# Linear attention in a hybrid network: when the second half's tokens are turned, and how the key and value banks are taken again

## The chip, the cores and the metric

The kernel runs on one core of a Trainium2 chip. A core has TensorE (PE in the rows; its weight loads are PEld), VectorE (DVE), ScalarE (ACT), GpSimd (POOL) and a sync engine (SP) that issues transfers. The metric is the device time of one execution in microseconds. Three runs of the kernel before took 209.59, 210.98 and 213.14 us, so the median is 210.98 us.

## The reference, cut to what matters

Six layers run one after the other on an input of 4 images x 256 tokens x 32 channels, each added to the stream: a deformable attention, a dynamic convolution, a causal attention, a mixture of experts, a linear attention with 16 heads, and a spectral filter. The change lies in the linear attention, which computes, on the normalised tokens:

```python
q = (x @ wq_w.T + wq_b).reshape(b, s, h, d)      # 16 heads x 32
k = (x @ wk_w.T + wk_b).reshape(b, s, h, d)
v = (x @ wv_w.T + wv_b).reshape(b, s, h, d)
q = jax.nn.elu(q) + 1.0
k = jax.nn.elu(k) + 1.0
...                                              # cos and sin of the position
kv_cos = jnp.einsum('bshx,bshz->bhxz', k_cos, v)
kv_sin = jnp.einsum('bshx,bshz->bhxz', k_sin, v)
qkv = jnp.einsum('bshx,bhxz->bshz', q_cos, kv_cos) + jnp.einsum('bshx,bhxz->bshz', q_sin, kv_sin)
denom = 1.0 / (jnp.einsum('bshd,bhd->bsh', q_cos, k_cos.sum(axis=1)) + ... + 1e-05)
o = qkv * denom[..., None]
return concat @ dense_w.T + dense_b
```

## The kernel before

Every engine has a program of its own, written out in order by hand, and engines wait for each other on counted steps (`v5`, `a5`, `t5` are the steps of VectorE, ScalarE and TensorE in the linear attention). An engine never passes over an instruction that waits.

The 1,024 tokens are 8 tiles of 128: tile `t` is image `t % 4`, half `t // 4` (256 tokens of an image are two halves). The normalised tokens `ln` hold 4 tiles of one half side by side, 128 x 128. `turned_rows` (L1843) transposes such a half on TensorE into a PSUM bank, and ScalarE's `rows_copied` (L857) copies it to `ln_rows`, where image b's 32 channels lie on partitions 32b to 32b+31. So the products of image b use one strip of 32 rows of the array, and those of the four images can run in the array side by side.

Each tile has a key product and a value product of 512 columns, and each product one PSUM bank of 512 numbers: `KBANK(t)` is `2t % 8`, `VBANK(t)` is `(2t+1) % 8` (L394). The eight banks hold the keys and values of tiles 0 to 3; tiles 4 to 7 take the same banks again. A bank is first given the bias (`tile_biases`, L1879: a product of 3 rows, bf16) and then the f32 product (`tile_products`, L1886). From the bank ScalarE makes `exp` of the keys (step `ek`, L874), VectorE makes the key features (`fk`, L1449), ScalarE copies the values times the cosine (`vc`, L651) and VectorE the values times the sine (`vs`, L1452). ScalarE and VectorE take the tiles in the order key 0, value 0, key 1, value 1 and so on; a bank is free when `fk` or `vs` of its tile is done.

TensorE's order before (L1893 to L1911): biases of keys 0 to 3 and values 0 to 2; the first half is turned into bank 7 (`turn0`); keys 0 to 3; bias of value 3; values 0 to 3; wait for `vs0`; the second half is turned into bank 1 (`turn1`), the bank that `vs0` frees; then the pairs of tiles (4, 5) and (6, 7), keys and then values, each after the `fk` or `vs` of both tiles whose banks it takes. ScalarE copies the second half's turned tokens (`rows1`) behind `ek3` (L876). Then `queries(0)` (L1913) fills banks 0 to 3 once `vs4` and `vs5` are done, `keys_values` (L1927) sums keys times values of groups 0 and 1 once `vs7` is done, and `queries(1)` takes the query banks again as VectorE's `query_features` (`fq0` to `fq3`, L1458) frees them.

`occupied` (L1559) issues products of `spare`, a tile of zeros (128 x 128 times 128 x 512, bf16), whose result nothing reads; the kernel has 113 of them at places where TensorE waits.

Of the kernel before, what the change touches and what calls it, by code (L numbers as in the profile page):

```python
# [22 lines left out]
P = 128  # L23
B, H, W, C = 4, 16, 16, 32
N = H * W
NH = N // P
T = B * NH
# [70 lines left out]
def hybrid(nc, x_ch, cst_d, front_d, pw_d, l1_d, attk_d, l2_d, moe_d, moeb_d, l3w_d, l3b_d, l3_d, turn_d, sigma_d, stu_d, toep_d, parity_d, out, DBG=()):  # L98
    with ExitStack() as ctx:  # L99
# [3 lines left out]
        def sem(name):  # L103
            return ctx.enter_context(nc.semaphore(name))
# [24 lines left out]
        c, f, p1, p2, p3 = columns(cst, CST), columns(front, FRONT), columns(l1, L1), columns(l2, L2), columns(l3, L3)  # L129
        ident = c["ident"]  # L130
# [53 lines left out]
        ln = sb("ln", [P, T * C])  # L184
# [23 lines left out]
        spare = sb("spare", [P, BANK], BF16)  # L208
# [8 lines left out]
        fk, vcs = arena[:, 0:4096], arena[:, 4096:4096 + T * HG * 4 * HCOLS]  # L217
# [40 lines left out]
        ln_rows = late2[:, 0:N]  # L258
# [5 lines left out]
        ps = ctx.enter_context(nc.psum_tensor("ps", [P, 8, BANK], F32))  # L264
# [35 lines left out]
        def unit_steps(u):  # L300
# [12 lines left out]
            if u >= 1:  # L313
# [4 lines left out]
        v1 = Steps(sem("vector_units"), " ".join(n for u in range(T) for n in unit_steps(u))  # L318
                   + f" logit{L - 1} peak{L - 1} keys{L} dots{L} mixed{L - 2} wdots{L} logit{L} peak{L} shift{L} part{L - 1} inv0 w4p{L} values{L} psum{L} inv1 mixed{L - 1} att0 mixed{L} att1")
# [15 lines left out]
                   + " ".join(f"fk{t} vs{t}" for t in range(T)) + " fq0 fq1 fq2 fq3 bias headz heads ks0 ksb0 fq4 fq5 fq6 fq7 ks1 ksb1 "  # L335
                   + "dcs deps dinv "
                   + " ".join(f"qn{i}" for i in range(8)) + " oc0 x50 oc1 x51")
        a5 = Steps(sem("scalar_linear"), "rows0 ek0 vc0 ek1 vc1 ek2 vc2 ek3 rows1 vc3 " + " ".join(f"ek{t} vc{t}" for t in range(4, T))
                   + " eq0 eq1 eq2 eq3 kv0 kv1 eq4 eq5 eq6 eq7 kv2 kv3")
        t5 = Steps(sem("tensor_linear"), "turn0 k0 k1 k2 k3 v0 v1 v2 v3 turn1 k4 k5 v4 v5 k6 k7 v6 v7"  # L340
                   + " q0 q1 q2 q3 kv0 kv1 q4 q5 q6 q7 kv2 kv3 den dsum "
                   + "ex0 ex1 ex2 ex3 ex4 ex5 ex6 ex7 out0 fold0 out1 fold1")

# [32 lines left out]
        def half_of(ap, q):  # L376

            return ap.rearrange("p (q n) -> p q n", q=2)[:, q, :]
# [268 lines left out]
        def _(act):  # L647
            act.dma_start(cst[:], cst_d).then_inc(d_cst, 16)

            def copy(out_ap, in_ap, steps, name, scale=1.0):  # L650
                nc.scalar.activation(out_ap, in_ap, ACT.Copy, scale=scale).then_inc(steps.sem, steps.step(name))  # L651
# [202 lines left out]
            act.wait_ge(t3.sem, t3["pt2"])  # L854
            copy(prob_t[:, 2 * 3 * P:3 * 3 * P], ps[:, 2, 0:3 * P], a3, "pt2")

            def rows_copied(t, a, q, bank):  # L857

                act.wait_ge(t.sem, t[f"turn{q}"])
                copy(half_of(ln_rows, q), ps[:, bank, 0:P], a, f"rows{q}")  # L860

            rows_copied(t4, a4, 0, 4)
            rows_copied(t4, a4, 1, 5)
# [7 lines left out]
            for t in range(T):  # L871
                h = t // B
                act.wait_ge(t5.sem, t5[f"k{t}"])
                nc.scalar.activation(fk[:, t * BANK:(t + 1) * BANK], ps[:, KBANK(t), :], ACT.Exp, bias=neg1[:])\  # L874
                    .then_inc(a5.sem, a5.step(f"ek{t}"))
                if t == 3:  # L876
                    rows_copied(t5, a5, 1, VBANK(0))
                act.wait_ge(t5.sem, t5[f"v{t}"])
                copy(vcv[:, t, :, :, 0:D], ps[:, VBANK(t), :].rearrange("p (g r n) -> p g r n", g=HG, r=4), a5, f"vc{t}",
                     c["cs"][:, 2 * h:2 * h + 1])  # L880
# [672 lines left out]
        def _(pe):  # L1553
            def mm(out_ap, lhsT, rhs, start=True, stop=True):
                return nc.tensor.matmul(out_ap, lhsT, rhs, start=start, stop=stop)  # L1555
# [284 lines left out]

                return mm(out_ap, ones[bias, 0:P], b, **kw)

            def turned_rows(v, t, q, bank):  # L1843

                pe.wait_ge(v.sem, v[f"ln{q}"])
                nc.tensor.transpose(ps[:, bank, 0:P], half_of(ln[:], q), ident).then_inc(t.sem, t.step(f"turn{q}"))  # L1846

            pe.wait_ge(g0.sem, g0["ones"])
            pe.wait_ge(d_moe_in, 4 * 16)
# [29 lines left out]
            def tile_biases(tiles, bank, w, **kw):  # L1879

                for t in tiles:
                    bias = BIAS[t % B]
                    ins = biased(ps[:, bank(t), :], bias, lin_b[bias, w], **kw)
                return ins

            def tile_products(name, tiles, bank, w, **kw):  # L1886

                for t in tiles:
                    b, rows = IMAGES[t % B]
                    mm(ps[:, bank(t), :], half_of(ln_rows, t // B)[rows, :], lin_w[rows, w], **kw)\  # L1890
                        .then_inc(t5.sem, t5.step(f"{name}{t}"))
# [5 lines left out]
            turned_rows(v5, t5, 0, 7)  # L1897
            pe.wait_ge(a5.sem, a5["rows0"])
            tile_products("k", range(B), KBANK, WK, start=False)
            tile_biases([B - 1], VBANK, WV, stop=False)  # L1900
            tile_products("v", range(B), VBANK, WV, start=False)
            pe.wait_ge(v5.sem, v5["vs0"])
            turned_rows(v5, t5, 1, VBANK(0))
            for pair in ((4, 5), (6, 7)):
                for name, bank, w, freed in (("k", KBANK, WK, "fk"), ("v", VBANK, WV, "vs")):
                    pe.wait_ge(v5.sem, v5[f"{freed}{pair[1] - 4}"])
                    if name == "v" and pair[0] == 4:
                        pe.wait_ge(a5.sem, a5["rows1"])
                    tile_biases(pair, bank, w, stop=False)
                    pe.wait_ge(a5.sem, a5["rows1"])  # L1910
                    tile_products(name, pair, bank, w, start=False)  # L1911

            def queries(pair):  # L1913

# [331 lines left out]
```

## Time and profile before

| | |
|---|---|
| median of three runs | 210.98 us (209.59 to 213.14) |
| profiled execution: its own time, its span | 210.59 us, 208.8 us |
| TensorE busy (matmuls) | 181.3 us, 87% of the span |
| VectorE busy | 152.4 us, 73% |
| ScalarE busy | 98.1 us, 47% |
| GpSimd busy | 39.2 us, 19% |
| mean granted clock of TensorE | 0.959 of full speed |
| chain that ended last | PE 65%, DVE 18%, ACT 6%, issue 4% |

The span runs from the first to the last instruction. A clock of 1.00 is 2.4 GHz and 0.50 is 1.2 GHz; a mean between them is a stretch with both. In a timeline, `x` is the number of instructions merged in a row, and the brackets tell the engine's idle time before it and what ended it. An f32 product of 512 columns is two matmul records. Ends of matmuls are modelled, so the start of whoever waits for one tells better when it was done.

### The profile page before, as it was taken

How to read it: one execution, taken by the hardware profiler on the slowest of the kernel's cores; microseconds unless marked ns; L12 is line 12 of the kernel's file. 1: busy time of each engine (PE TensorE's matmuls, PEld its weight loads, DVE VectorE, ACT ScalarE, POOL GpSimd, SP SyncE). 2: the span in 40 equal slices, each digit the busy share in tenths (PEclk: the TensorE clock that was granted, in tenths of full speed). 3: DMA queues.
4: the chain of work that ended last, by engine and by line, in shares of the span. 5: the costliest groups of instructions: out<-in, count | busy, mean ns of one | idle time of the engine just before them, and what ended most of it. 6: DMA issues, size and time to landing. Idle time of an engine off the chain costs nothing.

```text
span 208.8 us, 6984 instructions
## 1 busy us (share of the span) xinstructions
PE 181.3 (87%) x3052; PEld 132.1 (63%) x3052; DVE 152.4 (73%) x340; ACT 98.1 (47%) x242; POOL 39.2 (19%) x57
## 2 busy tenths in 40 slices
PE   7899989979898999975798898598499969978994
PEld 2677759979897989722345683254146827655872
DVE  2789997989999999869785266784848757647201
ACT  3743998679876867610204250300948610016200
POOL 5971000031440440440101103042000000120000
PEclk9999999999999999999999999969855899999999
DMA  6830346635743610000053130001200082000000
GB/s 182 301 116 2 66 179 184 188 130 191 207 135 123 199 33 6 5 0 5 13 172 102 39 101 0 0 5 38 75 13 3 5 180 38 3 0 3 0 3 25
DMA packets 9203, 16.03 MB, mean 77 GB/s; under 512 B 2536, under 2 KB 3912, under 8 KB 9044
## 3 DMA queue, kind: packets, MB, share of 16 engines
q1 hardware_dynamic: 9028, 15.28, 24.9%
q8 instruction: 24, 0.39, 0.8%
q10 hardware_dynamic: 144, 0.30, 0.4%
q14 instruction: 7, 0.06, 0.1%
HBM read 15.15 MB, written 0.42 MB: 75 GB/s over the span
## 4 chain that ended last, share of the span: by engine, by line
PE 65%; DVE 18%; ACT 6%; issue 4%; POOL 2%; DMA 2%; POOLq 1%; DVEq 0%
PE ps L1555 63%; POOL rstd L588 2%; DMA cst<-in_cst 2%; ACT arena L651 2%; DVE att L1134 1%; DVE stu_fq L1458 1%; ACT onehot L853 1%; DVE arena L460 1%; ACT table L651 1%; ACT arena L874 1%; DVE onehot L1084 1%; DVE arena L1539 1%; DVE arena L1064 1%; DVE table L1070 1%; POOLq L99 1%
## 5 line engine op out<-in xcount | busy, mean ns | idle before, releaser
L1555 PE MATMUL ps<-table,onehot 128*128 128x64 bf16 x1728 | 51.9, 193 | 3.3 <-issue 2.3
L1555 PEld LDWEIGHTS ps<-table,onehot 128*128 128x128 bf16 x1728 | 51.0, 98 | 4.5 <-issue 4.2
L1555 PE MATMUL ps<-spare 128*128 128x512 bf16 x113 | 33.5, 424 | 7.5 <-DVE rexp L1374 2.3
L735 ACT ACTIVATE arena<-ps 128x512 f32<-128x512 f32 (+1 forms) x40 | 21.4, 553 | 12.0 <-PE ps L1555 11.9
L460 POOL TENSOR_TENSOR arena<-arena,w4p 128x288 f32<-128x288 f32 x21 | 16.2, 800 | 55.2 <-DVE arena L460 55.1
L1555 PEld LDWEIGHTS ps<-spare 128*128 128x128 bf16 x113 | 10.5, 108 | 22.8 <-issue 5.4
L1555 PE MATMUL ps<-arena 128*32 128x66 f32 (+6 forms) x388 | 22.2, 279 | 0.2 <-DVE arena L1335 0.2
L651 ACT ACTIVATE arena<-ps 128x512 f32<-128x512 f32 (+4 forms) x17 | 7.3, 465 | 31.0 <-PE ps L1555 25.5
L1555 PEld LDWEIGHTS ps<-arena 128*32 128x32 f32 (+3 forms) x388 | 18.4, 148 | 4.3 <-issue 1.6
L588 POOL TENSOR_TENSOR rstd<-lvar,cst 128x4 f32<-128x4 f32 (+1 forms) x7 | 7.8, 1109 | 68.0 <-DVE lvar L953 56.5
L1084 DVE TENSOR_SCALAR onehot<-indexb,cst 128x2304 bf16<-128x2304 bf16 (+1 forms) x24 | 17.7, 771 | 0.0
L445 DVE TENSOR_TENSOR arena<-arena,q_tok 128x1152 f32<-128x1152 f32 x8 | 10.8, 1356 | 2.3 <-ACT arena L735 2.3
L651 ACT ACTIVATE indexb<-ps 128x128 f32<-128x128 f32 (+1 forms) x9 | 2.9, 330 | 20.5 <-PE ps L1846 17.2
L1110 DVE TENSOR_REDUCE dots<-arena 128x144 f32<-128x1152 f32 x8 | 10.8, 1347 | 0.1
L1134 DVE TENSOR_REDUCE att<-arena 128x32 f32<-128x1152 f32 x7 | 9.4, 1342 | 0.0
L1555 PE MATMUL ps<-onehot,indexb 32*128 32x512 f32 x32 | 7.7, 845 | 1.7 <-ACT indexb L651 1.7
L1547 DVE SCALAR_TENSOR_TENSOR table<-ps,window,arena 128x128 f32<-128x128 f32 x2 | 0.6, 346 | 11.3 <-PE ps L1555 11.3
L798 ACT ACTIVATE onehot<-onehot,pos 128x1152 bf16<-128x1152 bf16 x7 | 8.8, 1251 | 0.0
L749 ACT ACTIVATE pexp<-logit,peak 128x9 f32<-128x9 f32 x28 | 8.1, 301 | 0.4 <-DVE peak L1128 0.4
L1555 PE MATMUL ps<-qkv_pad,arena 128*128 128x256 f32 x34 | 8.1, 381 | 0.0
L1449 DVE SCALAR_TENSOR_TENSOR arena<-arena,ps 128x512 f32<-128x512 f32 x8 | 5.4, 680 | 2.9 <-ACT arena L874 2.9
L1452 DVE TENSOR_SCALAR arena<-ps,cst 128x512 f32<-128x512 f32 x8 | 6.0, 747 | 1.6 <-ACT arena L651 1.6
(281 smaller groups left out, 308.9 us busy)
## 6 DMA issues: line engine op xcount, KB each, us to landing
indexb<-index_rows SPq DMA_DIRECT2D x20, 288.0 KB, 3.4
stu_fq<-index_rows SPq DMA_DIRECT2D x8, 288.0 KB, 3.5
arena<-in_toep SPq DMA_DIRECT2D x2, 514.0 KB, 5.9
l<-in_l SPq DMA_DIRECT2D x1, 646.5 KB
stu_fq<-in_stu SPq DMA_DIRECT2D x1, 560.0 KB, 3.9
onehot<-in_l3w SPq DMA_DIRECT2D x1, 512.0 KB
table<-stu_mixed SPq DMA_DIRECT2D x4, 128.0 KB, 2.2
l<-in_l SPq DMA_DIRECT2D x1, 384.0 KB, 6.8
```

The lines of the kernel that those rows point to most:

```text
L445: return engine.tensor_tensor(out=prod_k.rearrange("p (g n d) -> p g n d", g=G, d=HC), in0=samples(u, 0).rearrange("p (g s) (n d) -> p g ( ...
L460: ins = engine.tensor_tensor(out=prod_v[u % 2].rearrange("p (g d s n) -> p g d s n", g=G, d=HC, s=K2)[:, g], in0=samples(u, 1).rearrange(" ...
L588: nc.gpsimd.tensor_tensor(out=out_ap, in0=in_ap, in1=exponent, op=ALU.pow).then_inc(g0.sem, g0.step(name))
L651: nc.scalar.activation(out_ap, in_ap, ACT.Copy, scale=scale).then_inc(steps.sem, steps.step(name))
L735: nc.scalar.activation(gv[:, b % 2, :, at:at + count, :], ps[:, SB[n % len(SB)], 0:count * SLOT].rearrange("p (s a d) -> p a s d", s=count ...
L749: ins = nc.scalar.activation(pexp[:, g * K2:(g + 1) * K2], logit[:, g * K2:(g + 1) * K2], ACT.Exp, scale=-1.0, bias=peak[:, g:g + 1], accu ...
L798: nc.scalar.activation(ohv[:, u % 2, 1, J - OWN:, :], ohv[:, u % 2, 1, J - OWN:, :], ACT.Relu, bias=pos1[:], scale=-1.0).then_inc(s_os, 1)
L1084: ins = nv.tensor_scalar(ohv[:, u % 2, q, js, :], ixb[u % 3][:, js, :], c["pidx"][:, q:q + 1], None, ALU.is_equal)
L1110: nv.reduce_sum(dots[:], prod_k.rearrange("p (n d) -> p n d", d=HC), axis=AX.X)\
L1134: nv.reduce_sum(tokhb(att[:])[:, h, b, :], prod_v[u % 2].rearrange("p (n k) -> p n k", k=4 * K2), axis=AX.X)\
L1452: nv.tensor_scalar(vcv[:, t, :, :, D:2 * D], ps[:, VBANK(t), :].rearrange("p (g r n) -> p g r n", g=HG, r=4), c["cs"][:, 2 * h + 1:2 * h + ...
L1555: return nc.tensor.matmul(out_ap, lhsT, rhs, start=start, stop=stop)
```

## The change

The two places in which rows move are on TensorE and on ScalarE, both in the linear attention. TensorE, before, from the turning of the first half (`ln`) to the first of the query products; `onehot,ones` is a bias (the name `onehot` is the memory that holds the weights by then), `onehot,indexb` a key or value product, `spare` a product of zeros:

```order
 L1846 MATMUL ps<-cst,ln 128x128 [waits vector_linear]
 L1555 MATMUL ps<-onehot,indexb 128x512 [waits scalar_linear]
 L1555 MATMUL ps<-onehot,indexb 128x512 x3
 L1555 MATMUL ps<-onehot,ones 128x512
 L1555 MATMUL ps<-onehot,indexb 128x512 x4
 L1846 MATMUL ps<-cst,ln 128x128 [waits vector_linear]
 L1555 MATMUL ps<-onehot,ones 128x512 [waits vector_linear]
 L1555 MATMUL ps<-onehot,ones 128x512
 L1555 MATMUL ps<-onehot,indexb 128x512 [waits scalar_linear]
 L1555 MATMUL ps<-onehot,indexb 128x512
```

The same place after the change, up to the biases of values 4 and 5:

```order
 L1846 MATMUL ps<-cst,ln 128x128 [waits vector_linear]
 L1555 MATMUL ps<-onehot,indexb 128x512 [waits scalar_linear]
 L1555 MATMUL ps<-onehot,indexb 128x512 x3
 L1846 MATMUL ps<-cst,ln 128x128 [waits vector_linear]
 L1555 MATMUL ps<-onehot,indexb 128x512 x3
 L1555 MATMUL ps<-onehot,ones 128x512 [waits scalar_linear]
 L1555 MATMUL ps<-onehot,indexb 128x512
 L1555 MATMUL ps<-onehot,ones 128x512 [waits vector_linear]
 L1555 MATMUL ps<-spare 128x512 x4
 L1555 MATMUL ps<-onehot,ones 128x512 [waits vector_linear]
 L1555 MATMUL ps<-onehot,indexb 128x512 x2
 L1555 MATMUL ps<-onehot,ones 128x512 [waits vector_linear] x2
```

The second turning stands ahead of values 0 to 2 now; value 3 waits for ScalarE's copy; and the bias of key 4 and four products of zeros stand between the waits for the two banks of keys 4 and 5.

ScalarE, from the copy of the first half's tokens; `indexb<-ps` is `rows0` or `rows1`, L874 is `ek`, `arena<-ps,cst` is `vc`:

```order
 L651 ACTIVATE indexb<-ps 128x128 [waits tensor_linear]
 L874 ACTIVATE arena<-ps,neg 128x512 [waits tensor_linear]
+L651 ACTIVATE indexb<-ps 128x128 [waits tensor_linear]
 L651 ACTIVATE arena<-ps,cst 128x16x32 [waits tensor_linear]
 L874 ACTIVATE arena<-ps,neg 128x512 [waits tensor_linear]
...
 L651 ACTIVATE arena<-ps,cst 128x16x32 [waits tensor_linear]
 L874 ACTIVATE arena<-ps,neg 128x512 [waits tensor_linear]
-L651 ACTIVATE indexb<-ps 128x128 [waits tensor_linear]
 L651 ACTIVATE arena<-ps,cst 128x16x32 [waits tensor_linear]
 L874 ACTIVATE arena<-ps,neg 128x512 [waits tensor_linear]
```

The copy `rows1` moves from behind `ek3` to behind `ek0`, ahead of `vc0`. VectorE's and SP's orders are unchanged.

In the code: `turn1` goes into columns 128 to 255 of bank 7, which is also the bank of value 3, so value 3 comes after `rows1`. For tiles 4 to 7 each bank's bias is issued when that bank alone is free; for keys 4 and 5 four zero products, for keys 6 and 7 two, are added to the first bank (its bias is in it, and they add zero) ahead of the wait for the second. The products of a pair follow both biases. Three lists of steps follow suit.

```diff
-        a5 = Steps(sem("scalar_linear"), "rows0 ek0 vc0 ek1 vc1 ek2 vc2 ek3 rows1 vc3 " + " ".join(f"ek{t} vc{t}" for t in range(4, T))
+        a5 = Steps(sem("scalar_linear"), "rows0 ek0 rows1 vc0 ek1 vc1 ek2 vc2 ek3 vc3 " + " ".join(f"ek{t} vc{t}" for t in range(4, T))
...
-        t5 = Steps(sem("tensor_linear"), "turn0 k0 k1 k2 k3 v0 v1 v2 v3 turn1 k4 k5 v4 v5 k6 k7 v6 v7"
+        t5 = Steps(sem("tensor_linear"), "turn0 k0 k1 k2 k3 turn1 v0 v1 v2 v3 k4 k5 v4 v5 k6 k7 v6 v7"
...
-            def rows_copied(t, a, q, bank):
+            def rows_copied(t, a, q, bank, at=0):
...
-                copy(half_of(ln_rows, q), ps[:, bank, 0:P], a, f"rows{q}")
+                copy(half_of(ln_rows, q), ps[:, bank, at:at + P], a, f"rows{q}")
...
-                if t == 3:
-                    rows_copied(t5, a5, 1, VBANK(0))
+                if t == 0:
+                    rows_copied(t5, a5, 1, 7, P)
...
-            def turned_rows(v, t, q, bank):
+            def turned_rows(v, t, q, bank, at=0):
...
-                nc.tensor.transpose(ps[:, bank, 0:P], half_of(ln[:], q), ident).then_inc(t.sem, t.step(f"turn{q}"))
+                nc.tensor.transpose(ps[:, bank, at:at + P], half_of(ln[:], q), ident).then_inc(t.sem, t.step(f"turn{q}"))
...
             tile_products("k", range(B), KBANK, WK, start=False)
+            turned_rows(v5, t5, 1, 7, P)
+            tile_products("v", range(B - 1), VBANK, WV, start=False)
+            pe.wait_ge(a5.sem, a5["rows1"])
             tile_biases([B - 1], VBANK, WV, stop=False)
-            tile_products("v", range(B), VBANK, WV, start=False)
-            pe.wait_ge(v5.sem, v5["vs0"])
-            turned_rows(v5, t5, 1, VBANK(0))
-            for pair in ((4, 5), (6, 7)):
-                for name, bank, w, freed in (("k", KBANK, WK, "fk"), ("v", VBANK, WV, "vs")):
-                    pe.wait_ge(v5.sem, v5[f"{freed}{pair[1] - 4}"])
-                    if name == "v" and pair[0] == 4:
-                        pe.wait_ge(a5.sem, a5["rows1"])
-                    tile_biases(pair, bank, w, stop=False)
-                    pe.wait_ge(a5.sem, a5["rows1"])
-                    tile_products(name, pair, bank, w, start=False)
+            tile_products("v", [B - 1], VBANK, WV, start=False)
+            for first, second in ((4, 5), (6, 7)):
+                for name, bank, w, freed, spares in (("k", KBANK, WK, "fk", 4 if first == 4 else 2), ("v", VBANK, WV, "vs", 0)):
+                    pe.wait_ge(v5.sem, v5[f"{freed}{first - 4}"])
+                    tile_biases([first], bank, w, stop=False)
+                    for _ in range(spares):
+                        mm(ps[:, bank(first), :], spare[:, 0:P], spare[:], start=False, stop=False)
+                    pe.wait_ge(v5.sem, v5[f"{freed}{second - 4}"])
+                    tile_biases([second], bank, w, stop=False)
+                    tile_products(name, (first, second), bank, w, start=False)
```

## Rows read from the trace of the kernel before

**Rows 1.** Chain that ended last, 125 to 175 us: start us, us, what.
```profile
150.52 0.18 ACT indexb L651
150.74 4.26 PE ps L1555 x16
...
160.28 4.66 PE ps L1555 x147
164.94 0.69 ACT stu_fq L888
```

**Rows 2.** Stretches: start:end us, busy us (count) of PE, PEld, DVE, ACT, POOL; PEclk; DMA.
```profile
135.00:140.00 5.00, 5.00 (x17) 2.07 (x16) 4.56 (x11) 0.00 (x0) 1.91 (x1) 0.66 0.02 5
146.00:148.00 2.00, 1.15 (x13) 0.28 (x5) 1.02 (x2) 1.75 (x3) 0.00 (x0) 1.00 0.30 77
148.00:150.00 2.00, 0.72 (x3) 0.23 (x3) 2.00 (x4) 2.00 (x5) 0.00 (x0) 0.84 0.30 75
155.00:156.00 1.00, 1.00 (x4) 0.00 (x0) 0.29 (x1) 1.00 (x2) 0.00 (x0) 0.50 0.00 0
162.00:164.00 2.00, 2.00 (x84) 1.87 (x80) 1.89 (x6) 1.12 (x3) 0.00 (x0) 0.74 0.00 0
168.00:172.00 4.00, 2.65 (x36) 1.12 (x36) 1.86 (x6) 0.66 (x2) 0.00 (x0) 1.00 1.00 218
```

**Rows 3.** Timeline of PE, linear attention: start us, us, what [idle before].
```profile
143.30 0.39 PE L1555 MATMUL ps<-onehot,ones 3*128 3x512 bf16 x3
143.63 0.82 PE L1555 MATMUL ps<-spare 128*128 128x512 bf16 x3
144.29 0.27 PE L1846 MATMUL ps<-cst,ln 128*128 128x128 f32 x1
...
145.91 0.38 PE L1555 MATMUL ps<-onehot,ones 3*128 3x512 bf16 x1
...
150.74 2.08 PE L1555 MATMUL ps<-onehot,indexb 32*128 32x512 f32 x4 [1.29 <-ACT indexb L651]
...
153.02 1.08 PE L1555 MATMUL ps<-onehot,indexb 32*128 32x512 f32 x4
...
160.28 3.33 PE L1555 MATMUL ps<-arena 128*32 128x66 f32 x128
163.54 0.71 PE L1555 MATMUL ps<-indexb,onehot 32*128 32x256 f32 x8
164.84 2.05 PE L1555 MATMUL ps<-arena 128*32 128x66 f32 x128
```

**Rows 4.** Timeline of ACT, the same stretch.
```profile
146.94 0.69 ACT L651 ACTIVATE arena<-ps,cst 128x512 f32<-128x512 f32 x1 [0.17 <-PE ps L1555]
...
150.53 0.73 ACT L651 ACTIVATE arena<-ps,cst 128x512 f32<-128x512 f32 x1
152.85 0.69 ACT L874 ACTIVATE arena<-ps,neg 128x512 f32<-128x512 f32 x1 [1.58 <-PE ps L1555]
154.98 0.69 ACT L651 ACTIVATE arena<-ps,cst 128x512 f32<-128x512 f32 x1 [1.45 <-PE ps L1555]
...
160.12 2.42 ACT L888 ACTIVATE stu_fq<-ps,neg 128x512 f32<-128x512 f32 x4 [0.97 <-PE ps L1555]
```

**Rows 5.** Timeline of DVE, the same stretch.
```profile
147.66 0.75 DVE L1452 TENSOR_SCALAR arena<-ps,cst 128x512 f32<-128x512 f32 x1 [0.17 <-ACT arena L651]
148.33 0.68 DVE L1449 SCALAR_TENSOR_TENSOR arena<-arena,ps 128x512 f32<-128x512 f32 x1
...
151.44 0.74 DVE L1452 TENSOR_SCALAR arena<-ps,cst 128x512 f32<-128x512 f32 x1
...
156.97 0.75 DVE L1452 TENSOR_SCALAR arena<-ps,cst 128x512 f32<-128x512 f32 x1
...
159.48 0.74 DVE L1452 TENSOR_SCALAR arena<-ps,cst 128x512 f32<-128x512 f32 x1
160.84 2.48 DVE L1458 SCALAR_TENSOR_TENSOR stu_fq<-stu_fq,ps 128x512 f32<-128x512 f32 x4 [0.61 <-ACT stu_fq L888]
```

## The prediction
> **What bounds the kernel now.** I read the chain of waits first: around the change it runs over ScalarE up to the copy `rows1` at 150.52, then 4.26 us over TensorE without a break, and from 160.28 another 4.66 us of TensorE [rows 1]. Then the stretches, for the clock. In 146 to 150 TensorE is busy 1.15 and 0.72 us of 2 each; the mean clock of the second stretch, 0.84, means that it fell from 2.4 to 1.2 GHz at about 149.4 (0.16 / 0.5 x 2 = 0.64 us at the lower level). It is back at about 163 (0.26 / 0.5 x 2 = 1.04 us of 162 to 164) [rows 2]. So for 13.6 us products run at half speed, and these are the key and value products of tiles 4 to 7, both batches of queries in part, and the sums of keys times values. Then the timelines of the three engines: TensorE stands idle 1.29 us for `rows1` [rows 3], which itself stands behind seven evictions on ScalarE; when keys 4 and 5 come, slowly, ScalarE has waited 1.58 us for them and again 1.45 us for values 4 [rows 4]. VectorE paces everything else: `vs0` to `vs3` are six starts in 3.78 us, 0.63 us each, and `vs7` to the first `fq` is a wait again [rows 5]; ScalarE's evictions take (150.53 - 146.94 - 0.18) / 6 = 0.57 us each [rows 1, 4], so it could keep ahead of VectorE.
>
> **The turning moved ahead of the values (a loss first).** `turn1` lasts 0.27 us like `turn0` [rows 3]. It uses the whole array between products on strips of 32 rows. The row of three biases side by side at 143.30 and the zeros behind them at 143.63 price a change: a product of 512 columns streams in (144.29 - 143.63) / 3 = 0.22 us, so 0.1 us is left [rows 3]. Two changes and the turning are 0.4 to 0.5 us, nothing at best if they fit under ScalarE's `ek0`; I take 0.4. Values 0 began about 145.9, with the bias issued right behind them [rows 3], so `vc0` goes from 146.94 to 147.34 and `vs0` from 147.66 to 148.06. `rows1` runs behind `ek0`, while ScalarE waits for values 0 anyway, so it costs nothing there; without that cover it costs its 0.18 us.
> The Trainium skill, TensorEngine Tiling (Array Packing), Key Properties, says that changing the tiling mode drains the TensorE, which speaks against turning and zeros in between; if each change also waited for a product's tail (0.39 - 0.22 = 0.17 us), the sum below would be about 207.2 in place of 207.1. The trace agrees with some drain, at 0.1 us a change.
>
> **The wait for `rows1` (removed).** `vc3` stands at 150.53 + 0.4 - 0.18 = 150.75 and `ek4` can follow at 151.32, if keys 4 are there. They need `fk1`, which ends at 148.33 + 0.4 + 0.68 = 149.41 [rows 5]. At the lower clock keys 4 and 5 take 2.08 us (150.74 to 152.82) [rows 3], values 4 and 5 with their biases 154.98 - 152.85 = 2.13 us [rows 4]; at the full clock half, 1.04 and 1.07. So keys come at 150.5 (wanted 151.3), values at 151.6 (wanted 151.9). Keys 6 and 7 need `fk3` at 151.9, and come at 153.0 (wanted 153.6), values 7 at 154.1 (wanted 154.2). At the full clock ScalarE and VectorE never stop.
>
> **The zero products.** Six of 0.22 us. The four stand in the wait between `fk0` and `fk1`: values 3 end about 148.2 (ready once `rows1` is copied at 147), the zeros at 149.1, `fk1` at 149.4, so they cost nothing. The two for keys 6 end about 152.0 against `fk3` at 151.9: 0.1 us, under the 0.6 us that keys 6 have to spare. At the lower clock they take 0.44 us each and cover nothing (first rival). What they are to keep is the clock: TensorE would be busy some 3.1 of the 4 us from 146 to 150, where it was 1.87 when the clock fell, and about 6 of the 8 us after. In 168 to 172 it was busy 2.65 of 4 and the clock stayed at 1.00 [rows 2]. I take it as kept. Banks taken singly let the biases go earlier; they are 0.22 us beside other work, so nothing.
>
> **The sum.** VectorE runs from `vs0` on without a stop: `vs3` at 151.44 + 0.4 = 151.84, eight starts later `vs7` at 156.88, over at 157.62 in place of 160.22: 2.6 us gained. What is late next: `queries(0)` needs `vs5`, now 151.84 + 4 x 0.63 + 0.75 = 155.1. From `vs5` to the first `eq` it took 160.12 - 157.72 = 2.40 us slow; the second batch took 164.94 - 163.54 = 1.40 us at the full clock [rows 1, 3 to 5]. So `eq0` starts at 156.5 and VectorE finds it done when `vs7` is issued: `fq0` at 157.5, `fq3` over 2.48 us later, 160.0, where it was 163.3. The sums of groups 0 and 1 start at 157.65 and take the 2.05 us of groups 2 and 3 in place of 3.33 [rows 3]: 159.7. The second queries then wait for `fq3` and end 1.40 us later, 161.4, where `eq4` started at 164.94: **3.5 us gained**. Behind that the clock was full already and no step waits for a fixed time (the filter's transfer is issued by `kv3`, and moves along), so the gain goes through. The profiled execution took 210.59 us, 0.39 below the median of the runs shown: 210.59 - 3.5 = **207.1 us**.
>
> **Rivals.**
> 1. *The clock falls all the same, and the zeros stand in the way.* Against the change: at 155 to 156 TensorE was busy all the time with products on two strips, and the clock stayed at 0.50 [rows 2]. Before, products of tiles 6 and 7 run on the other two strips beside values 4 and 5: four records at 153.02, while `vc4` only starts at 154.98 [rows 3, 4]. Zeros take the whole array, so keys 6 would come behind values 5. Slow throughout: keys 149.45 + 2.08, values + 2.13 = 153.7, zeros and bias 1.3, keys 157.1, values 159.2; then `vc6`, `ek7`, `vc7` 0.57 us apart and `vs7` behind them, over at 161.8 in place of 160.2: 210.59 + 1.6 = 212.2 us, slower than before. It decides once values 6 come later than the 154.2 at which ScalarE wants them. For the forecast stands that the clock came back while TensorE ran the spare zeros of 135 to 140 [rows 2]. Chance 0.12.
>  The Trainium skill, TensorE: Matmul & The Clock Gate, Part 3 (The mechanism), says that a weight load goes ahead of a running product only where the two use different row groups. The trace agrees: the records at 153.02 begin within the values of 4 and 5.
> 2. *The clock holds until the queries and falls in the gap ahead of `vs7`* (queries done 156.5, sums from 157.65). Then the sums end at 157.65 + 3.33 = 161.0 and the queries 2.40 later, 163.4: only 1.5 us gained, 209.1 us. For it: the first fall, too, came where TensorE waited for VectorE. Against: this gap is 1.15 us, where TensorE idled 1.29 us for `rows1` alone and had been little busy before. Chance 0.12.
> 3. *The stretch 135 to 140, which the change doesn't touch, keeps its clock in the executions timed.* The mean there was 0.66, so 3.4 us at half speed [rows 2]; at full speed the same work takes up to 1.7 us less: 205.4 us. The runs of the kernel before differ by 3.5 us, so something of this kind differs among them. Chance 0.16.
>
> **Range and chances.** The forecast has 0.60; its own range is 206.0 to 208.2 (the 0.4 us of the turning between nothing and 0.7, and some hand-overs of 0.1). The range of 205.0 to 210.6 takes in rivals 2 and 3, and leaves out the first and a tail below. A measurement of this kernel can tell about 2% from no change, 4.2 us, and the border is 206.8: a little over a third of the forecast case and all of the third rival lie below it, so faster 0.40; rival 2, most of rival 1 and the rest of the forecast are same, 0.57; slower by 2% (over 215.2) needs rival 1 with the lower clock lasting through the second sums, 0.03.
>
> **What would show it.** Clock 1.00 through 144 to 164; `rows1` behind `ek0` and no TensorE idle time on it; ScalarE with no wait of over 0.2 us between `ek1` and `vc7`; `vs0` 0.4 us later; VectorE's sixteen steps 0.63 us apart, `vs7` over near 157.6; `fq3` to `eq4` 1.4 us. A clock of 0.50 in 150 to 158 would mean rival 1, in 158 to 161 alone rival 2. The forecast would also be wrong if VectorE's start were later by much more than 0.4 us, since each tenth there goes through to `vs7`.

## The result: 1.1% faster, and the profile after

The changed kernel takes 209.12 us (median of 20 runs, 207.36 to 212.71), the kernel before 211.83 (20 runs beside them, 209.59 to 213.14). The ratio is 0.9891 with an interval of 0.9862 to 0.9919: a gain of 2.3 us, 1.7 to 2.9 by the interval, 2.7 by the medians. The forecast had 3.5 us and 207.1, with 206.0 to 208.2 as its own range.

The profiled execution of the changed kernel is a slow one, 212.70 us, because TensorE's clock fell ahead of the linear attention; it can be read from that stage on. Two lines of its page, the busy tenths of TensorE and its clock in 40 slices of 5.3 us:

```profile
PE   7799989899899999975898989959996978978994
PEclk9999999999999999999559998788999999999999
```

The clock is full from the 29th slice to the end. Its stretches (start:end us, busy us and count of PE, PEld, DVE, ACT, POOL; PEclk; DMA share and GB/s):

```profile
99.98:110.22 10.24, 9.32 (x25) 3.60 (x24) 6.60 (x32) 1.52 (x6) 0.55 (x1) 0.50 0.32 95
130.70:134.11 3.41, 3.41 (x9) 1.15 (x8) 3.14 (x11) 0.00 (x0) 1.03 (x2) 0.50 0.00 0
140.94:144.36 3.42, 3.42 (x10) 1.23 (x9) 3.27 (x5) 0.00 (x0) 1.49 (x1) 0.50 0.03 7
144.36:149.30 4.94, 4.56 (x33) 2.80 (x31) 3.00 (x12) 0.00 (x0) 1.33 (x2) 1.00 0.05 14
149.30:166.43 17.13, 14.72 (x226) 8.17 (x224) 13.91 (x26) 13.20 (x24) 0.73 (x1) 1.00 0.16 35
```

The first three rows are the falls ahead of the stage, 17.1 us together. The last row is the stage: from the first turning (`turn0`) to the fifth exponential of the queries (`eq4`), at 2.4 GHz throughout. In the kernel before the same two events are 20.65 us apart (144.29 to 164.94), 13.65 of them at 1.2 GHz [rows 1 to 3]. The three engines in the stage (start us, us, engine, line, what, and in brackets the idle time before it with its releaser), TensorE first:

```profile
149.31 0.27 PE L1846 MATMUL ps<-cst,ln 128*128 128x128 f32 x1
...
151.03 0.33 PE L1846 MATMUL ps<-cst,ln 128*128 128x128 f32 x1
...
153.20 1.04 PE L1555 MATMUL ps<-spare 128*128 128x512 bf16 x4
154.57 0.39 PE L1555 MATMUL ps<-onehot,ones 3*128 3x512 bf16 x1 [0.33 <-DVE arena L1449]
...
156.82 0.60 PE L1555 MATMUL ps<-spare 128*128 128x512 bf16 x2
157.36 0.39 PE L1555 MATMUL ps<-onehot,ones 3*128 3x512 bf16 x1
...
162.76 2.05 PE L1555 MATMUL ps<-arena 128*32 128x66 f32 x128 [1.16 <-DVE arena L1452]
...
170.24 1.60 PE L1555 MATMUL ps<-stu_fq,onehot 128*32 128x256 f32 x16 [0.64 <-DVE onehot L1479]
```

ScalarE:

```profile
151.70 0.27 ACT L651 ACTIVATE indexb<-ps 128x128 f32<-128x128 f32 x1
152.44 0.69 ACT L651 ACTIVATE arena<-ps,cst 128x512 f32<-128x512 f32 x1 [0.48 <-PE ps L1555]
...
156.45 0.73 ACT L874 ACTIVATE arena<-ps,neg 128x512 f32<-128x512 f32 x1
...
161.55 2.42 ACT L888 ACTIVATE stu_fq<-ps,neg 128x512 f32<-128x512 f32 x4
...
166.44 2.43 ACT L888 ACTIVATE stu_fq<-ps,neg 128x512 f32<-128x512 f32 x4 [1.18 <-PE ps L1555]
```

VectorE:

```profile
153.17 0.75 DVE L1452 TENSOR_SCALAR arena<-ps,cst 128x512 f32<-128x512 f32 x1 [0.65 <-ACT arena L651]
...
161.97 0.74 DVE L1452 TENSOR_SCALAR arena<-ps,cst 128x512 f32<-128x512 f32 x1
162.63 2.47 DVE L1458 SCALAR_TENSOR_TENSOR stu_fq<-stu_fq,ps 128x512 f32<-128x512 f32 x4
...
171.96 0.42 DVE L1492 TENSOR_TENSOR onehot<-ps,onehot 128x256 f32<-128x256 f32 x1 [1.78 <-PE ps L1555]
```

`rows1` at 151.70 follows `ek0` at once. `ek4` at 156.45 has no wait. VectorE's steps run from `vs0` at 153.17 to `vs7` over at 162.71 without a gap. TensorE waits for VectorE alone, 0.33, 0.55 and 1.16 us, but for 0.37 us ahead of the keys, where it waits for `rows0` as before. The table sets the prediction's times against these; each is counted from its own `turn0`, which takes out what happened ahead of the stage.

| us behind `turn0` | before | predicted | after |
|---|---|---|---|
| `vs0` starts | 3.38 | 3.77 | 3.85 |
| `ek4` starts | 8.56 | 7.03 | 7.14 |
| `vs7` over | 15.94 | 13.33 | 13.40 |
| first `eq` starts | 15.83 | 12.21 | 12.24 |
| `fq3` over | 19.03 | 15.71 | 15.78 |
| `eq4` starts | 20.65 | 17.11 | 17.12 |

So the stage gave 3.53 us, where 3.5 had been forecast. From `eq4` to the end of VectorE's last step it is 42.20 us, against 41.70 before: 0.50 us went at 170.24, where the last 16 products of the denominators (`denom` of the reference, with which the queries' result is divided) took 1.60 us instead of 1.07, and VectorE waited 1.78 us for them at 171.96. The execution as a whole was nevertheless 2.1 us longer than that of the kernel before. What follows asks two things: which part of the change gave the 3.53 us, and why the medians moved by 2.3 to 2.7 only.

### The profile page after: what moved, and what is told of

Its sections match the earlier page's. It is cut to its first block, busy times and chain, and to the rows that moved or that the text cites. A ratio compares the mean times of both kernels' runs of the same rounds, so it can differ in the third digit from the quotient of the medians.

```text
span 210.8 us, 6994 instructions
## 1 busy us (share of the span) xinstructions
PE 184.1 (87%) x3058; PEld 133.3 (63%) x3058; DVE 152.1 (72%) x340; ACT 97.9 (46%) x242; POOL 39.3 (19%) x57
## 4 chain that ended last, share of the span: by engine, by line
PE 66%; DVE 19%; ACT 5%; issue 4%; DMA 2%; POOL 2%; POOLq 1%; DVEq 0%
PE ps L1555 64%; DVE arena L1452 3%; DVE arena L1449 2%; DMA cst<-in_cst 2%; POOL rstd L588 2%; DVE att L1134 1%; DVE stu_fq L1458 1%; ACT onehot L853 1%; DVE arena L460 1%; ACT table L651 1%; DVE onehot L1084 1%; ACT arena L651 1%; DVE arena L1539 1%; DVE arena L1064 1%; DVE table L1070 1%
## 5 line engine op out<-in xcount | busy, mean ns | idle before, releaser
L1555 PE MATMUL ps<-spare 128*128 128x512 bf16 x119 | 38.8, 467 | 6.8 <-ACT onehot L651 2.3
L1555 PEld LDWEIGHTS ps<-spare 128*128 128x128 bf16 x119 | 12.5, 116 | 25.7 <-issue 10.7
L735 ACT ACTIVATE arena<-ps 128x512 f32<-128x512 f32 (+1 forms) x40 | 21.3, 553 | 13.7 <-PE ps L1555 13.6
L1555 PE MATMUL ps<-arena 128*32 128x66 f32 (+6 forms) x388 | 21.1, 255 | 1.3 <-DVE arena L1452 1.2
L1555 PEld LDWEIGHTS ps<-arena 128*32 128x32 f32 (+3 forms) x388 | 17.2, 130 | 5.2 <-issue 1.6
L1555 PEld LDWEIGHTS ps<-qkv_pad,arena 128*128 128x128 f32 x34 | 6.2, 189 | 0.9
```

The source lines that it names most:

```text
L735: nc.scalar.activation(gv[:, b % 2, :, at:at + count, :], ps[:, SB[n % len(SB)], 0:count * SLOT].rearrange("p (s a d) -> p a s d", s=count ...
```

## The experiments: which part gives the gain

**Without the zeros, and the earlier turning alone.** The first kernel is the changed one without its six zero products; the second keeps the earlier turning alone, with the key banks taken in pairs as before.

```diff
# e1
-  spares in (("k", KBANK, WK, "fk", 4 if first == 4 else 2), ("v", VBANK, WV, "vs", 0)):
+  spares in (("k", KBANK, WK, "fk", 0), ("v", VBANK, WV, "vs", 0)):
# e2: the loop over (4, 5) and (6, 7) again as
+  for pair in ((4, 5), (6, 7)):
+      for name, bank, w, freed in (("k", KBANK, WK, "fk"), ("v", VBANK, WV, "vs")):
+          pe.wait_ge(v5.sem, v5[f"{freed}{pair[1] - 4}"])
+          tile_biases(pair, bank, w, stop=False)
+          tile_products(name, pair, bank, w, start=False)
```

> The changed kernel without its six products of zeros. Theory A (the zeros hold the clock through the stage): without them the clock falls to 0.50 somewhere in the 14 us behind the first turning, the stretch from the first turning to the first exp of the second query batch grows from the 17.1 us of the changed kernel by 1 to 3 us, and the median is 1 to 3 us above that of the changed kernel (210 to 212 us). Theory B (the earlier turning alone keeps TensorE busy enough; the zeros are not needed): clock 1.00 and 17.1 us in that stretch, the same time as the changed kernel (209.1 us) within 0.5 us.

> The changed kernel's turning and copy of the second half, but banks waited for in pairs as before and no zeros. If the wait for the copied tokens was the whole cause of the low clock and of the idle TensorE, this is as fast as the changed kernel (209.1 us). If taking banks singly and filling the wait is what counts, it is 1 to 3 us slower, like the kernel without zeros; a difference between the two of under 0.5 us says that taking the banks singly is worth nothing by itself.

Measured: 211.58 us without zeros, ratio 0.9993 (0.9944 to 1.0041), and 211.60, ratio 0.9993 (0.9941 to 1.0046), for the turning alone. Neither differs from the kernel before by more than the runs can tell. The stretch at the lower clock without the zeros (e1):

```profile
151.72:161.96 10.24, 9.79 (x161) 7.56 (x162) 8.64 (x16) 7.04 (x12) 0.00 (x0) 0.50 0.01 2
```

TensorE's keys 6 and 7 in the timeline of e1:

```profile
151.60 2.23 PE L1555 MATMUL ps<-onehot,indexb 32*128 32x512 f32 x4
```

ScalarE's eviction of values 6 there:

```profile
155.75 0.69 ACT L651 ACTIVATE arena<-ps,cst 128x512 f32<-128x512 f32 x1 [1.45 <-PE ps L1555]
```

The clock falls at 151.72, 7.9 us behind `turn0`; keys 6 and 7, just begun, take 2.23 us where they took 1.25 in the changed kernel, and ScalarE waits 1.45 us for values 6. The stages take 19.68 and 19.80 us. The wait for `rows1` is gone in both, and that alone is worth nothing that these runs can tell: the time goes into slow products. A profile of the order before whose clock falls at the same place says the same: in e15, below, it falls 7.90 us behind `turn0`, 7.89 in e1, it is low for 10.24 us in both, and the stages take 19.63 and 19.68 us. `vs7` is over 14.65 us behind `turn0` with single banks and 14.98 with pairs, so single banks are worth some 0.3 us there at most, by one profile of each.

**The zeros alone.** The order of the kernel before, with nine zero products where TensorE waits.

```diff
# e6
+  pe.wait_ge(v5.sem, v5["fk0"])
+  occupied(4, KBANK(4))
   pe.wait_ge(v5.sem, v5["vs0"])
   turned_rows(v5, t5, 1, VBANK(0))
   ...
   tile_biases(pair, bank, w, stop=False)
+  if name == "k" and pair[0] == 4:
+      for _ in range(5):
+          mm(ps[:, bank(4), :], spare[:, 0:P], spare[:], start=False, stop=False)
```

> The kernel before with its own order (second half turned behind values 3, copied behind ek3, banks taken in pairs) and nine products of zeros in its waits: four behind fk0 in the bank of key 4, five on top of the biases of keys 4 and 5 while TensorE waits for rows1. Theory Z (the zeros, by holding the clock, make nearly all of the gain; kernels with the earlier turning and without zeros took the time of the kernel before): clock 1.00 in the stage, first turning to fifth exp of the queries 18.0 to 18.6 us, 1.5 to 2.5 us below the kernel before in the median. Theory T (both parts are needed, since the wait for rows1 lets the clock fall whatever fills it): a lower clock in the stage and within 0.5 us of the kernel before.

Measured: 210.86 us, ratio 0.9967 (0.9923 to 1.0011). Two stretches of e6:

```profile
151.00:158.54 7.54, 6.11 (x49) 2.79 (x51) 6.71 (x12) 6.52 (x13) 0.00 (x0) 1.00 0.14 34
158.54:165.37 6.83, 6.22 (x158) 4.93 (x154) 5.43 (x12) 3.90 (x8) 0.00 (x0) 0.50 0.01 4
```

The first sums of e6, on TensorE's timeline:

```profile
160.38 3.75 PE L1555 MATMUL ps<-arena 128*32 128x66 f32 x128 [0.61 <-DVE arena L1452]
```

The clock holds through the keys and values, and `vs7` is over at 13.93, near the 13.40 of the changed kernel. It falls at 158.54 instead, while the queries run behind two waits of TensorE for VectorE (0.60 and 0.56 us), and the sums of groups 0 and 1 take 3.75 us in place of 2.05. This is much like the prediction's second rival, seen in this kernel but not in the changed one: the fall comes in the queries, one wait ahead of the gap that the rival named, and the cost is the rival's: `eq4` stands at 19.67, 2.55 us behind the changed kernel, of which 0.53 are there at `vs7` already, and 2.0 were named. So these nine zeros hold the clock through the keys and values, but not to the end of the stage, and the six of the change do so with the earlier turning. That no placing of zeros would do without the turning is not shown: none was tried in the waits of the queries.

The Trainium skill, TensorE: Matmul & The Clock Gate, section A second HAM failure mode: psum-queue depth-cycling, tells of a kernel whose short idle times between groups of products made the clock go down and up again. The rows above agree in so far as the fall at 158.54 comes behind short waits, with TensorE busy 6.11 of the 7.54 us ahead of it; in the changed kernel it was busy 6.66 us in the same stretch behind `turn0` (153.91 to 161.45), and the clock stayed at 1.00.

**The turning behind values 0 to 2.** This undoes the 0.47 us by which `vs0` comes later; it also has the zeros ahead of the stage that are told next.

```diff
# e7, against e3
-  turned_rows(v5, t5, 1, 7, P)
   tile_products("v", range(B - 1), VBANK, WV, start=False)
+  turned_rows(v5, t5, 1, 7, P)
# and rows_copied(t5, a5, 1, 7, P) behind vc0, where it was behind ek0
```

> The changed kernel with the further zeros ahead of the stage, and the second half turned behind values 0 to 2 (ahead of value 3 alone) and copied behind vc0 instead of ahead of it. If the turning ahead of the values is what delays VectorE (vs0 at 3.85 us behind the first turning in place of 3.38), vs0 comes back to 3.4 us, vs7 is over at 13.0 us in place of 13.4, and the median is 0.4 us below the same kernel with the turning ahead (208.1): 207.7 us. If VectorE's pace then waits for value 3 or for key 4 instead, 208.1 us as before.

Measured: 207.74 us, ratio 0.9858 (0.98 to 0.9916); e3, below, has 0.9846. `vs0` is back at 3.38, but `vs7` is over at 13.48. ScalarE's timeline in e7:

```profile
151.90 0.69 ACT L651 ACTIVATE arena<-ps,cst 128x512 f32<-128x512 f32 x1 [0.39 <-PE ps L1556]
...
154.70 0.69 ACT L651 ACTIVATE arena<-ps,cst 128x512 f32<-128x512 f32 x1 [0.37 <-PE ps L1556]
```

It now waits 0.39 us for values 4 and 0.37 for values 6, which it didn't in the changed kernel, and so VectorE gives back what it gained at the start. The 0.47 us were the price of the earlier turning at one end; taken there, they are paid at the other. The median is the 207.7 us that were expected, but not for the expected reason, as `vs7` was to be over at 13.0: against e3 the ratio shows no gain, and the number is luck.

## The experiments: where the rest of the gain is

**Zeros ahead of the stage.** 14 zero products around the end of the first attention and 18 short ones behind the experts, in the changed kernel (e3) and in the kernel before (e4), so that the clock falls less often ahead of the stage.

```diff
+  occupied(4, 6)
   occupied_after(v1, ("inv0", 3), bank=6)
   weights_prepared("linear low")
+  occupied(5, 6)
   ...  # between and behind the turns of the attention
+  occupied(3, 6)
+  occupied(2, 6)
   ...  # behind the experts; VectorE's read of their banks waits for these
+  pe.wait_ge(v4.sem, v4["rlog0"])
+  for _ in range(18):
+      ins = mm(ps[:, 0, BANK // 2 + 16:], spare[:, 0:P], spare[:, 0:BANK // 2 - 16])
+  ins.then_inc(t4.sem, t4.step("zeros"))
```

> The changed kernel with further products of zeros ahead of the linear attention (14 of 512 columns around the end of the first attention, 18 of 248 columns behind the experts' products), so that the clock should not fall in 94 to 100 and in 132 to 136, where TensorE idles in both kernels. Expected: clock 1.00 from 90 us to the end, 2 to 4 us less than the changed kernel: 205 to 207 us, and less spread between runs.

> The kernel before with the same further zeros ahead of the linear attention. With the falls ahead of the stage taken away in both, the difference to the changed kernel with them is the stage's own. Theory 1 (the profiled execution of before was a costly one in this stage, and in others the clock falls later or comes back sooner): 2.2 to 2.8 us slower than the changed kernel with the zeros ahead. Theory 2 (the stage gains 3.5 us in all executions, and the changed kernel gives 1 us back outside it): 3.3 to 3.7 us slower.

Measured: 208.12 us for e3, ratio 0.9846 (0.9787 to 0.9905), and 209.99 for e4, ratio 0.9918 (0.9877 to 0.9959). Both beat the kernel before, and e3 and e7 have the lowest ratios of this study. In the profile of e3 the clock is at 1.00 from 72 us on, as expected, but the time stays above the 205 to 207 us that were expected. The change is worth 1.9 us between e4 and e3, less than either theory had (2.2 to 2.8, or 3.3 to 3.7), though the profiles have the stage 3.6 us apart: in that of e4 the clock is low for 13.65 us of the stage, and the stage takes 21.27 us; in e3 it is 17.65, 0.5 us more than in the changed kernel, because TensorE stood still in the second queries with nothing that released it, 0.23 us by the modelled ends and 0.50 from the start of the product before (timeline of e3):

```profile
161.79 0.71 PE L1556 MATMUL ps<-indexb,onehot 32*128 32x256 f32 x8 [0.23 <-issue]
```

**Both kernels again.** One more profile of each, unchanged.

> The kernel before once more, for a second profile of the same program. Theory 1 (its stage costs differ with where the clock falls and returns): the stretch from the first turning to the fifth exp of the queries differs from the 20.65 us of the first profile by 0.5 us or more, and the part behind it is 41.7 us. Theory 2 (the stage costs the same in every execution, and the differences lie elsewhere): 20.6 us within 0.2.

> The changed kernel once more. Both theories: 17.1 us from the first turning to the fifth exp of the queries at clock 1.00. The 0.5 us that its first profile lost in the denominators' products, where no semaphore was waited for, is there again (42.2 us behind the fifth exp, or 17.6 us before it) if it is a standstill of TensorE's instruction supply behind the fast sums; 17.1 and 41.7 us if it was chance.

Measured: the kernel before took 210.88 us, its stage 20.65 and the rest 41.71; the changed one took 208.47, its stage 17.12 and the rest 41.70. The stage repeats to the hundredth in both. The 0.5 us of the denominators don't: there was no such standstill this time. `turn0` came at 144.48 before and at 145.69 after, though nothing ahead of it is changed; in the second case the clock was low for 6.8 us ahead of it, in the first for 3.4.

**The stage shifted.** Two to ten zero products ahead of the experts' sum move the stage against the clock: e10 and e12 have five of them, e11 and e13 ten, e14 to e17 two, three, six and eight, all on the kernel before except e12 and e13.

```diff
   pe.wait_ge(g0.sem, g0["gated"])
+  occupied(5, 4)
   expert = gated[:, NV * E * C:].rearrange("p (t e c) -> p e t c", e=E, c=C)
```

> The kernel before with five products of zeros, 128x512 each, ahead of the experts' sum: the stage of the linear attention comes about 1.1 us later in the execution, and nothing in it is changed. The question is why the two kernels differ by 2.3 to 2.7 us in their medians where the stage alone gave 3.53 us. Theory 1: the low stretch of the clock falls at times that don't follow the kernel's work, so what the stage of the kernel before loses depends on when it begins, and both profiles of it (20.65 us from the first turning to the fifth exponential of the queries) caught it at the same, costly place. Then the stage takes another time here, 17.5 to 20.2 us, with the clock low for another part of it. Theory 2: the order of the work fixes it, and the rest of the gain is lost elsewhere: 20.65 us within 0.2 again, with the clock low for 13.65 us.

> The same with ten such products, so that the stage comes about 2.1 us later than in the kernel before. Theory 1: a stage that differs from 20.65 us and from that with five products, 17.5 to 20.2 us. Theory 2: 20.65 us within 0.2.

> The changed kernel with the same five products ahead of the experts' sum. Its zeros stand where TensorE waited, so both theories expect the clock to stay full through the stage wherever it begins: 17.12 us, or 17.6 with a standstill of TensorE that nothing releases. By theory 1 the two changed kernels then differ from the two kernels before, taken together, by less than 3.5 us in the stage. A fall of the clock in the stage would speak against both.

> The changed kernel with ten such products: 17.12 us, or 17.6 with a standstill, by both theories; the mean of the stage over both shifts stands against that of the kernel before as above.

> The kernel before with two products of zeros, 128x512, ahead of the experts' sum, some 0.4 us. In its four profiles so far the clock was low for 13.65 us in the stage, begun 5.09, 5.11, 5.11 or 6.45 us behind the first turning, and the stage took 20.65 to 21.25 us. Theory 1: other beginnings are possible, between 3.7 and 5.0 us or 7.1 and 8.4 us behind the turning, and there the clock is back sooner: 10.24 us at the lower level and a stage of 18 to 19.8 us. Theory 2: the stage loses the same wherever the clock falls, 13.65 us at the lower level and 20.6 to 21.3 us, and the gain is lost ahead of the stage or behind it.

> The same with three products, some 0.6 us. Theory 1: a stage of 18 to 19.8 us if the clock falls between 3.7 and 5.0 or 7.1 and 8.4 us behind the turning. Theory 2: 20.6 to 21.3 us.

> The same with six products, some 1.3 us, and the same numbers: theory 1 has 18 to 19.8 us where the clock falls between 3.7 and 5.0 or 7.1 and 8.4 us behind the turning, theory 2 has 20.6 to 21.3 us wherever it falls.

> The same with eight products, some 1.7 us, and the same numbers. If all four stages lie at 20.6 to 21.3 us, theory 1 has no ground left in eight executions.

All profiles of the two orders, with the clock's fall counted from `turn0`; only the zeros ahead differ. "Low for" is the time at the lower clock in the stage, and "rest" runs from `eq4` to the end of VectorE's last step:

| | clock falls at | low for | stage | rest |
|---|---|---|---|---|
| before; e8; e11 | 5.09; 5.11; 5.11 | 13.65 | 20.65 | 41.70; 41.71; 41.70 |
| e14 | 4.77 | 13.65 | 20.49 | 41.69 |
| e16 | 6.00 | 13.65 | 21.06 | 41.70 |
| e10 | 6.45 | 13.65 | 21.25 | 41.70 |
| e4 | 6.96 | 13.65 | 21.27 | 41.70 |
| e17 | 7.10 | 10.24 | 19.76 | 41.70 |
| e15 | 7.90 | 10.24 | 19.63 | 41.70 |
| after; e9; e12; e13 | not in the stage | 0 | 17.12 | 42.20; 41.70; 41.95; 41.86 |
| e3 | not in the stage | 0 | 17.65 | 41.72 |

The stretch at the lower clock in e15:

```profile
155.54:165.78 10.24, 10.20 (x166) 6.27 (x158) 8.14 (x15) 7.26 (x13) 0.00 (x0) 0.50 0.01 2
```

The same in e17:

```profile
156.17:166.41 10.24, 10.20 (x118) 5.76 (x116) 7.39 (x13) 6.96 (x12) 0.00 (x0) 0.50 0.03 9
```

Of the first four shifts e11 gave the 20.65 us of theory 2 and e10, at 21.25, the number of neither; e12 and e13 kept the 17.12 us that both theories had. Where the fall comes 7.1 to 7.9 us behind `turn0`, the lower clock ends sooner and the stage takes 19.7 us: theory 1 had these beginnings and this size. Its other place, 3.7 to 5.0 us, missed: e14 began at 4.77 and lost 13.65 us like the rest. So the order of the kernel before loses 2.5 to 4.1 us in the stage. Over nine executions it takes 20.60 us on average, the changed order 17.23 over five, with the standstill of e3: 3.37 us. That is a cause of spread, but it takes only 0.16 us off the 3.53; theory 2 is right about most of what is missing, which is not in the stage. The shifted kernels stand here for other executions of the kernel before; its own two profiles both have 20.65, and that its runs spread in the same way is not shown.

Behind the stage the changed order loses 0.19 us on average (41.89 against 41.70), by standstills of TensorE in the denominators, which nothing releases. On TensorE's timeline of e12:

```profile
168.48 1.27 PE L1555 MATMUL ps<-stu_fq,onehot 128*32 128x256 f32 x17 [0.94 <-issue]
```

And of e13:

```profile
169.62 1.50 PE L1555 MATMUL ps<-stu_fq,onehot 128*32 128x256 f32 x22 [0.66 <-issue]
```

Only a part of each counts, 0.25 and 0.16 us, since TensorE would have waited there for VectorE in any case. Of the nine profiles of the order before one has such a standstill, e11, where the weight loads stop for 0.43 us at 172.33; it lies ahead of a wait for VectorE and costs nothing. Whether the change makes them likelier or this is chance, so few profiles can't tell.

Ahead of the stage the code of the two kernels is the same, so I take it that their executions differ there by luck. Each run lists its mean clock and its span, and (1 - clock) / 0.5 x span is its time at the lower clock: 19.8 us on average over 49 runs of the kernel before, 8.0 over the 20 of the changed one. A straight line through these runs gives 0.30 us of time for a us at the lower clock before, 0.27 after. The nine profiles of the order before are low for 12.9 us on average in the stage, so by estimate some 6.9 us lie ahead of it, against 8.0 after: 1.1 x 0.27 = 0.3 us to the disadvantage of the changed kernel's runs.

The account: 3.37 (stage) - 0.19 (behind it) - 0.3 (ahead of it) = 2.9 us, where the means of the twenty runs of each differ by 211.60 - 209.44 = 2.2 and the medians by 2.7. It lies at the upper end of the ratio's interval, 1.7 to 2.9. What is left, 0.2 to 0.7 us, I haven't placed; it is no more than the runs can tell.

## Why the prediction was wrong in its sum

**What held.** The turning ahead of the values cost 0.47 us, predicted 0.4 within 0.4 to 0.5. The wait for `rows1` left, and `ek4` came 0.1 us from where it was put. The zeros cost nothing: the four end at 154.24, and TensorE still waits 0.33 us for VectorE. The clock was at 1.00 through the stage in all five profiles of the changed order, so the first rival didn't come; without the zeros it falls in the profiles of e1 and e2, and their twelve runs each take the time of the kernel before. VectorE never stopped, and the queries, the `fq` steps and the sums followed within 0.1 us each. The second rival's gap ahead of the sums stayed at 2.4 GHz, though e6 shows that the clock can fall near there.

**What failed** is the last step: "the gain goes through", from a profiled execution that stood "0.39 below the median". The stage's 3.5 us were right for that execution, and in e9 the part behind the stage took the 41.70 us of before; but the sum took one execution for the base, and the gain of one stage for that of the whole kernel. Two terms of it were wrong.
- *The base.* 210.59 us was 0.39 below the median of three runs, but 1.24 below that of all twenty, 211.83. Two things made that execution a cheap one, both ahead of the stage: its clock was low there for 3.4 us, where some 6.9 is the average (3.5 x 0.27 = 0.9 us), and the table products (1,728 products with the tile `table`, long ahead of the stage) took from 29.37 to 86.66, 57.29 us, where the ten profiles in the order before, e4 and e6 among them, have 58.2 on average (0.9 us). The stage itself was as dear as on average, 20.65 against 20.60. These estimates make 1.8 us, more than the 1.24 that they have to explain.
- *The gain.* 3.5 us in the stage became 2.3 to 2.7 us of time, by the account above: the clock at another time in other executions and e3's standstill in the stage (0.16 together), standstills behind the stage (0.19), more of the lower clock ahead of it (0.3), and a rest of 0.2 to 0.7 that is not placed: for that part the cause stays open.

1.24 for the base and 0.8 for the gain (3.5 - 2.7) are the 2.0 us between 207.1 and 209.12. The wide range, 205.0 to 210.6, held the time; the forecast's own, 206.0 to 208.2, did not. That the wide one held it owes something to luck, as it was widened downwards and upwards for rivals 2 and 3, and neither came in a profile of the changed kernel.

**What the third rival lacked.** It had seen that 135 to 140 can keep or lose its clock from execution to execution, and took only the good side of it. It also priced 3.4 us at the lower clock at up to 1.7 us; at the 0.27 of the runs they are worth 0.9. In the profiles of the two orders the clock is low ahead of the stage for 3.4 to 17.1 us, at about 0.3 us each; the changed kernel's own profile is at the bad end. Against the best that is 13.7 x 0.27 = 3.7 us by estimate, as much as it won in the stage. A forecast from one profile needed a term for that, of both signs.

**On size.** A chance of 0.40 for more than 2% faster took 206.8 us as its border, 3.8 us below the profiled execution. The stage's best case was 3.53: from the middle of the runs, and not from a cheap one, it could not have come near.

## What to carry over

Take a wait away and fill what is left of it in the same step: the wait alone was worth nothing here that the runs could tell, the filling alone, as it was tried, under 1%, and both together 3.5 us in the stage, because with either alone later products of the stage ran at half clock. Forecast a stage from the profile's rows, but set the base from the median of many runs, and give the part of the kernel that is not changed a spread of its own. To see whether a small gain is real, count each time from an event at the stage's start: the changed kernel's stage agreed to 0.01 us between executions that differed by 4 us as a whole. Where the clock falls inside the stage even that is not enough: the order before spread there by 1.6 us.

## What the runs showed of the hardware

The clock can fall at other times for the same order of work. In nine executions the fall came from 4.77 to 7.90 us behind the same event. The seven up to 6.96 us lasted 13.65 us, the two from 7.10 us on 10.24, and the cost was 2.5 to 4.1 us.

TensorE stands still now and then with nothing that the profile names as releaser. In the table products of the changed kernel's first profile, TensorE's timeline:

```profile
40.19 1.49 PE L1555 MATMUL ps<-table,onehot 128*128 128x64 bf16 x45 [0.93 <-issue]
```

Its weight loads:

```profile
40.19 3.79 PEld L1555 LDWEIGHTS ps<-table,onehot 128*128 128x128 bf16 x128 [1.05 <-issue]
```

Weight loads and products stop together. In these products such standstills, 0.4 to 1.8 us each, lie at numbers of TensorE's instructions, weight loads counted, that are 256 or a multiple of 256 apart; the executions have two to eight of them, at different ones of these numbers, and they make up most of the difference between 57.0 us (e1) and 60.0 us (e10) for the same products. The standstills in the denominators keep to the same count: in the changed kernel's first profile, e12, e13 and e11 they come a multiple of 256 instructions behind those in the table products. So the loss behind the stage is of this kind. The page of that profile lists, in its part on the DMA queues (packets, MB, share of 16 engines):

```profile
q8 instruction: 24, 0.39, 0.8%
```

If this queue brings TensorE's instructions, which the profile leaves open, its 24 packets for 2 x 3058 of them are about 256 in each. That the standstills come from the supply of instructions fits this, but was not tried.
